# Stacks by halves in the prologue, and half head values ahead of the ranks in the last image

## What was changed

In the prologue ScalarE runs one small activation before its first real one. The stacks are made in halves, and the scores of the first four tiles wait only for both key halves and the first query half. The turns of the value weights, the turn of a bias and the first values, which stood in a row before and behind the scores, are put between the scores, in place of most filler matmuls. The two copies of the maxima rows go to ScalarE and VectorE instead of both to ScalarE.

In the last image the first half of heads 0 and 1 is computed before the second half of ln1 is turned; ScalarE takes the sum of the second half before VectorE makes its low part; the ranks of the image before move to another bank and stand behind the turn; VectorE computes the gates of the image before behind the low parts of heads 0 and 1, and no longer ahead of the head weights.

```diff
 # TensorE, image(last)
                 if last:
                     pe.wait_ge(A[1].drained, A[1].after(i - 1, "ln2", 1))
-                    keep_clock(bank_a[1], ident, 14)
-                if not first:
-                    rank(i - 1)
+                    keep_clock(bank_a[1], ident, 6)
+                    for hd in range(2):
+                        head_values_half(i, hd, 0)
                 turn_ln1(i, 1)
...
+                if last:
+                    rank(i - 1)
+                    head_values_half(i, 0, 1, range(2))
+                    head_sums(i)
+                    head_values_half(i, 0, 1, range(2, 3))
+                    head_values_half(i, 1, 1)
+                    pe.wait_ge(A[0].drained, A[0].after(i - 1, "rank"))
+                    keep_clock(bank_a[0], ident, 6)
 # TensorE, a new function
+            def head_values_half(i, hd, h, terms=range(3)):
+                s = S[hd % 2]
+                if h == 0:
+                    pe.wait_ge(s.drained, s.before(i, "vh", hd // 2))
+                pe.wait_ge(lnT_high, 2 * i + h + 1)
+                for n in terms:
+                    w, t = ((wv_hi, lnT_hi), (wv_lo, lnT_hi), (wv_hi, lnT_lo))[n]
+                    if n == 2:
+                        pe.wait_ge(lnT_low, 2 * i + h + 1)
+                    for r in range(2):
+                        dst, src = (a[:, r * HALF:(r + 1) * HALF].rearrange("c (k p) -> c k p", p=P)[:, :, h * (P // 2):(h + 1) * (P // 2)]
+                                    for a in (bank_s[hd % 2], t))
+                        last = mm(dst, w[:, hd * C:(hd + 1) * C], src, start=(n == 0), stop=(n == 2))
 # TensorE, prologue
-            turn_wv()
-            pe.wait_ge(consts_made, 3)
+            keep_clock(bank_c[1], ident, 5)
             for n in range(TILES):
                 first_scores_by_query(n)
-                keep_clock(bank_c[1], ident, 2)
-            pe.wait_ge(loaded["wv"], 48)
-            project_first_v()
+                if n in (1, 2):
+                    turn_wv(n - 1)
+                elif n == 3:
+                    turn_bp()
+                    keep_clock(bank_c[1], ident, 2)
+                elif n >= 4:
+                    project_first_v(n // 2 - 2, range(n % 2 * 2, n % 2 * 2 + 2))
+            pe.wait_ge(S[0].drained, S[0].after(0, "first", K - 1))
+            keep_clock(bank_s[0], ident, 3)
             max_rows(0)
 # ScalarE
+                nc.scalar.activation(warm[:], minus_half[:], ACT.Identity)
...
+                if last:
+                    high_ln1T(i, 0)
+                    sum_ln1T(i, 0)
+                    high_ln1T(i, 1)
+                    sum_last_half(i)
                     gate_exps(i - 1)
 # VectorE, image(last)
+                if last:
+                    pick_second(i - 1)
+                    dve.wait_ge(last_summed, 1)
+                    low_lnT(i, 1)
+                    dve.wait_ge(lnT_low, 2 * i + 2)
+                    dve.sem_inc(Cb[1].drained, 1)
                     keep_ranks(i - 1)
...
                 if last:
                     set_slots(i - 1)
-                    set_gates(i - 1)
...
                 low_head_values(i, 1)
+                if last:
+                    set_gates(i - 1)
 # VectorE, prologue
-            dve.wait_ge(qk_high, 2)
-            make_stacks(0)
+            first_high(0)
+            first_stack(q_stack, 0, 0)
+            first_stack(k_stack, STACK, 0)
+            first_high(1)
+            first_stack(k_stack, STACK, 1).then_inc(stack_step, 1)
+            first_stack(q_stack, 0, 1).then_inc(stack_step, 1)
```

More of the change, by code:

```diff
@@ L144, in conv_attn_moe_kernel @@
         minus_half = sb("minus_half", [P, TILES])
+        warm = sb("warm", [P, TILES])
         rstd = sb("rstd", [P, TILES])
@@ L249, in order_a @@
                     order += next_image(i + 1)
+                elif h == 0:
+                    order += [("rank", last - 1, 0)]
+                if i < last:
                     order += [("turned", i, 0)] * (h == 0) + [("xt", i + 1, 0)]
@@ L257, in order_s @@
             for i in range(IMAGES):
-                order += [("rank", i - 1, 0)] * (i > 0 and b == 0) + [("vh", i, k) for k in range(HEADS // 2)]
+                order += [("rank", i - 1, 0)] * (0 < i < IMAGES - 1 and b == 0) + [("vh", i, k) for k in range(HEADS // 2)]
                 if i + 1 < IMAGES:
@@ L275, in ranking @@
         def ranking(i):
-            return (A[0], bank_a[0]) if i == IMAGES - 1 else (S[0], bank_s[0])
-        stack_step, max_step = sem("stack_step"), sem("max_step")
+            return (A[0], bank_a[0]) if i >= IMAGES - 2 else (S[0], bank_s[0])
+        stack_step, max_step, last_summed = sem("stack_step"), sem("max_step"), sem("last_summed")
         norm_step, gate_step = sem("norm_step"), sem("gate_step")
@@ L509, in turn_ln1, with turn_wv, turn_bp @@
                 turn_half(bank_c[h], ln1, h).then_inc(Cb[h].filled, 1)
-            def turn_wv():
+            def turn_wv(h):
                 pe.wait_ge(loaded["turn"], 32)
[L513 to L517, removed]
+                pe.wait_ge(A[h].drained, A[h].before(0, "wv"))
+                for j in range(4):
+                    last = nc.tensor.transpose(bank_a[h][:, j * C:(j + 1) * C], wvD_s[:, 4 * h + j, :], ident)
+                last.then_inc(A[h].filled, 1)
+            def turn_bp():
                 pe.wait_ge(A[0].drained, A[0].before(0, "bp"))
@@ L521, in head_sums @@
             def head_sums(i):
-                for h in range(2):
-                    pe.wait_ge(Cb[h].drained, Cb[h].after(i, "ln1"))
+                pe.wait_ge(Cb[0].drained, Cb[0].after(i, "ln1"))
+                if i == IMAGES - 1:
+                    pe.wait_ge(last_summed, 1)
+                else:
+                    pe.wait_ge(Cb[1].drained, Cb[1].after(i, "ln1"))
                 for hd in range(HEADS):
@@ L545, in head_values @@
                 last.then_inc(s.filled, 1)
+            def head_values_half(i, hd, h, terms=range(3)):
[11 more added lines that the diff above has]
+                        last = mm(dst, w[:, hd * C:(hd + 1) * C], src, start=(n == 0), stop=(n == 2))
+                if h == 1 and terms.stop == 3:
+                    last.then_inc(s.filled, 1)
             def biases(i):
@@ L699, in image @@
                     project_v(i + 1, 0)
+                if not first and not last:
+                    rank(i - 1)
                 if last:
                     pe.wait_ge(A[1].drained, A[1].after(i - 1, "ln2", 1))
-                    keep_clock(bank_a[1], ident, 14)
-                if not first:
-                    rank(i - 1)
+                    keep_clock(bank_a[1], ident, 6)
+                    for hd in range(2):
+                        head_values_half(i, hd, 0)
                 turn_ln1(i, 1)
                 if last:
-                    keep_clock(bank_a[1], ident, 5)
+                    keep_clock(bank_a[1], ident, 3)
                 if not last:
@@ L712, in beside @@
                         scores_by_query(i + 1, n)
-                head_values(i, 0)
-                head_sums(i)
-                head_values(i, 1)
+                if last:
+                    rank(i - 1)
+                    head_values_half(i, 0, 1, range(2))
[4 more added lines that the diff above has]
+                    keep_clock(bank_a[0], ident, 6)
+                else:
+                    head_values(i, 0)
+                    head_sums(i)
+                    head_values(i, 1)
                 beside(0)
@@ L752, in image, with project_first_v @@
                     project_xt(i + 1)
-            def project_first_v():
-                for h in range(2):
+            def project_first_v(h, js):
+                if js.start == 0:
+                    pe.wait_ge(loaded["wv"], 48)
                     pe.wait_ge(Cb[h].drained, Cb[h].before(0, "v"))
-                    for j in range(4):
-                        n = 4 * h + j
-                        last = mm(bank_c[h][:, j * C:(j + 1) * C], xc[:, n * P:(n + 1) * P], wvT_s[:])
+                for j in js:
+                    n = 4 * h + j
+                    last = mm(bank_c[h][:, j * C:(j + 1) * C], xc[:, n * P:(n + 1) * P], wvT_s[:])
+                if js.stop == 4:
                     last.then_inc(Cb[h].filled, 1)
             def first_scores_by_query(n):
-                if n == 0:
-                    pe.wait_ge(stack_step, 1 + STACK_STEPS)
+                pe.wait_ge(stack_step, 2 + n // 4)
                 s = S[n % 2]
@@ L787, in _ @@
             project_xt(0)
-            turn_wv()
-            pe.wait_ge(consts_made, 3)
+            keep_clock(bank_c[1], ident, 5)
             for n in range(TILES):
                 first_scores_by_query(n)
-                keep_clock(bank_c[1], ident, 2)
-            pe.wait_ge(loaded["wv"], 48)
-            project_first_v()
+                if n in (1, 2):
[5 more added lines that the diff above has]
```

(76 more changed lines are left out.)

## The program it belongs to

```python
# x: (4, 128, 32, 32) f32, here four images of 128 channels x 1024 pixels
q, k, v = Wq @ x + bq, Wk @ x + bk, Wv @ x + bv          # 16, 16, 128 rows
x = gamma * (v @ softmax(q.T @ k / 4).T) + x             # spatial attention
t = tokens(x)                                            # 1024 tokens x 128 per image
h = layernorm(t) @ qkv_w + qkv_b                         # linear attention: 8 heads, raw reshape to (2, 8, 128, 1024)
q, v = h[:, 0], h[:, 1]
attn = einsum('bhdn,dr->bhrd', q, lunchbox) * scale      # only the sum of q over n, and of lunchbox over r, matters
res  = einsum('bhrd,bhdn->bhnd', attn, v)
t = t + res.reshape(...) @ proj_w + proj_b
# mixture of experts: 8 experts, hidden 341, each token goes to its two best
gates = normalised top-2 of softmax(layernorm(t) @ router_w.T)
t = t + sum over e of gates_e * (silu(f @ w1_e.T) * (f @ w3_e.T)) @ w2_e.T      # f = layernorm(t)
```

## The kernel as it stood

| what | us |
|---|---|
| median of three runs | 463.19 |
| profiled execution (span) | 455.4 (453.6) |
| TensorE busy / VectorE / ScalarE / GpSimd | 423.1 / 314.5 / 207.3 / 157.8 |
| first scores of the prologue on TensorE, start | 11.64 |
| first values (16 records on TensorE) | 21.91 to 23.86 |
| transposes of the maxima | 23.70 to 24.74 |
| last image: second half of ln1 turned | 246.06 to 246.72 |
| last image: head sums on TensorE | 249.77 to 251.69 |
| last image: the eight gate steps on VectorE | 249.67 to 251.38 |
| last image: first head value on ScalarE, start | 252.41 |
| TensorE, 285 to 310 | busy 24.11 of 25 |

### Its profile

One profiled execution on the slowest core, in us unless ns is written; L12 is line 12 of the kernel. 1 busy time (PEld: TensorE's weight loads), 2 busy tenths in 40 slices (PEclk: granted clock), 3 DMA queues, 4 the chain that ended last, 5 costly groups with the idle time before them and its releaser, 6 DMA issues.

```text
span 453.6 us, 9438 instructions
## 1 busy us (share of the span) xinstructions
PE 423.1 (93%) x2971; PEld 373.4 (82%) x2971; DVE 314.5 (69%) x840; ACT 207.3 (46%) x391; POOL 157.8 (35%) x163
## 2 busy tenths in 40 slices
PE   7999999999899999999999897999999999999984
PEld 5689667898676998677998796989999899997973
DVE  7865786665898467996758697788766656665642
ACT  4070532741523723424612743677555445554641
POOL 1011000001003355011463485446777734443440
PEclk9999979999999999899999999999999999999997
DMA  7082000010000020000120412114333222229325
GB/s 236 2 238 104 0 1 0 1 47 2 0 1 18 25 79 25 0 7 18 54 79 24 115 35 62 31 50 111 97 87 87 67 80 64 68 54 298 125 82 185
DMA packets 23622, 30.22 MB, mean 67 GB/s; under 512 B 5074, under 2 KB 16978, under 8 KB 23448
## 3 DMA queue, kind: packets, MB, share of 16 engines
q1 hardware_dynamic: 19256, 20.63, 15.8%
q0 software_dynamic: 4320, 8.99, 5.8%
HBM read 17.44 MB, written 12.16 MB: 65 GB/s over the span
## 4 chain that ended last, share of the span: by engine, by line
PE 59%; DVE 17%; POOL 8%; issue 7%; DMA 4%; ACT 4%; SPq 1%; POOLq 0%; DVEq 0%; ACTq 0%
PE bank_c L428 27%; PE bank_s L428 19%; PE bank_a L428 5%; POOL y_dram L1583 5%; DVE row_max_sb L1042 3%; PE bank_c L635 3%; POOL xs_dram L1538 2%; DVE values_sb L1108 2%; ACT probs_sb L868 2%; DVE ln_sb L1080 2%; DMA probs_sb<-xs_dram 2%; DMA values_sb<-y_dram 1%; DVE t_sb L1065 1%; PE bank_a L614 1%; PE bank_a L473 1%
## 5 line engine op out<-in xcount | busy, mean ns | idle before, releaser
L1538 POOL DMA_INDIRECT xs_dram<-ln_rows_sb,slots_sb x64 | 67.4, 1053 | 85.9 <-issue 56.7
L911 ACT ACTIVATE values_sb<-bank_s,g_head_sb 128x1024 fp32r<-128x1024 f32 x32 | 35.5, 1114 | 64.8 <-PE bank_s L428 53.6
L428 PE MATMUL bank_c<-v_ext_sb,probs_sb 128*128 128x129 f32 x512 | 61.4, 276 | 1.8 <-DVE t_sb L1065 1.6
L1583 POOL DMA_INDIRECT y_dram<-probs_sb x48 | 46.3, 965 | 45.2 <-ACT probs_sb L978 40.6
L428 PEld LDWEIGHTS bank_c<-v_ext_sb,probs_sb 128*128 128x128 f32 x512 | 59.4, 191 | 3.0 <-DVE t_sb L1065 1.2
L428 PE MATMUL bank_c<-values_sb,wp_hi_sb 128*128 128x256 f32 x256 | 53.8, 288 | 0.0
L428 PE MATMUL bank_s<-probs_sb,lnT_hi_sb 128*128 x142 | 51.2, 361 | 0.9 <-issue 0.9
L1528 POOL TENSOR_TENSOR rstd_sb<-var_eps_sb,minus_half_sb 128x4 f32<-128x4 f32 x16 | 16.5, 1029 | 100.5 <-DVE var_eps_sb L1074 100.5
L428 PEld LDWEIGHTS bank_c<-values_sb,wp_hi_sb 128*128 128x128 f32 x256 | 42.0, 188 | 5.3 <-issue 4.4
L428 PE MATMUL bank_s<-probs_sb,lnT_lo_sb 128*128 x142 | 45.4, 320 | 0.0
L428 PE MATMUL bank_s<-w_rest_sb,lnT_hi_sb 128*128 x142 | 45.2, 318 | 0.0
(11 more groups left out here) (226 smaller groups left out, 917.9 us busy)
## 6 DMA issues: line engine op xcount, KB each, us to landing
values_sb<-y_dram SPq DMA_DIRECT2D x16, 256.0 KB, 4.7
probs_sb<-xs_dram SPq DMA_DIRECT2D x48, 66.0 KB
w_rest_sb<-in_w_dram SPq DMA_DIRECT2D x1, 2728.0 KB, 13.1
xc_sb<-in_x_dram SPq DMA_DIRECT2D x4, 512.0 KB, 3.5
values_sb<-xs_dram SPq DMA_DIRECT2D x23, 66.0 KB, 2.0
xs_dram<-ln_rows_sb,slots_sb POOLq DMA_INDIRECT x64, 2.3
y_dram<-probs_sb POOLq DMA_INDIRECT x48
xs_dram<-pads_sb SPq DMA_DIRECT2D x1, 528.0 KB, 7.8
```

The lines of the kernel that those rows point to most:

```text
L428: return nc.tensor.matmul(bank, lhsT, rhs, start=start, stop=stop)
L911: nc.scalar.activation(vh_hi[:, hd % RING, :], bank_s[hd % 2][:, :], ACT.Copy, scale=g_head[:, hd:hd + 1]).then_inc(vh_high, 1)
L1538: G.indirect_dma_start(xs_dram, bass.IndirectOffsetOnAxis(ap=slots[:, i, k:k + 1], axis=0), ln2x(i)[:, k // TILES, k % TILES, :], None).th ...
L1583: G.indirect_dma_start(y_dram, bass.IndirectOffsetOnAxis(ap=x_rows[k][:, C:C + 1].bitcast(I32), axis=0), y_rows[k], None).then_inc(scatter ...
```

## Forecast, written ahead of the run

The prediction took queues other than TensorE's as the bound: VectorE's in the prologue, GpSimd's in the last image. Minus 1.9 and plus 3.2 made about 1.3 us more: 464 us, range 458.5 to 467.5.

## On the chip

Change in run time: +0.79%.

The changed kernel took 462.63 us (median of 26 runs, 457.93 to 469.63), the kernel before 459.02 us (median of 26 runs of its own, 453.69 to 467.17). The ratio is 1.0079, with a 95% interval of 1.0047 to 1.0111: the change costs 0.8%, about 3.6 us. The three runs known before the prediction had their median at 463.19, 4 us above that of the longer series. The profiled execution after has a span of 460.8 us against 453.6. Each ratio here is taken from the fast executions alone, those within 1.5% of the kernel's quickest, so it need not be the quotient of the two medians.

What follows compares the result with a forecast made beforehand.

Steps and rivals of the forecast that it cites:

- 1.9 us won in the prologue: Prologue: second scores start near 23.6 instead of 25.50 and the rest of the program follows, minus 1.9 us.
- 3.2 us lost in the last image: Last image: later gates delay GpSimd's scatters and the rstd behind them, plus 3.2 us.
- The sign: Whole kernel: about 1.3 us slower; chances 0.02 faster by over 2%, 0.95 within 2%, 0.03 slower by over 2%.
- the late scatters: Last image: gates end near 257.0, and GpSimd's scatters, which began at 253.80, start 3.2 us later.
- 1.6 from the first scores: Prologue: half casts and half stacks bring the first scores to about 10.0 instead of 11.64, 1.6 us.
- 0.3 from the rest: Prologue: values behind the scores and the two maxima copies side by side add 0.3 us of gain.
- VectorE's own pace: Prologue: VectorE taken as the bound, its eight row maxima following back to back for 10.32 us.
- The head values: Last image: first head values some 0.8 us sooner, lost in the wait for the rstd.
- The late rstd: Last image: the rstd behind the 16 scatters, ending at 279.74 before, ends 3.2 us later.
- The step that failed: Last image: scatters starting 3.2 us later end the rstd 3.2 us later.
- a clock term: TensorE's clock falls in three more 11.3 us slices with fewer fillers, 3.4 us each: about 474 us.

## Looking back

### Why the prediction was right in sign and short in size

The forecast was a small loss, 1.3 us more at 464 us, made of 1.9 us won in the prologue and 3.2 us lost in the last image. Measured were 462.63 us, inside the range, and a loss of 0.79% (0.47 to 1.11), about 3.6 us. The sign and the late scatters were right; the size was not, and the prologue's gain came in part another way than was said. That 464 lies so near 462.63 is luck: it was built on 463.19 us, the median of three runs of the kernel before, 4 us above the 459.02 us of the longer series, and this made up for the 2.3 us that the forecast loss was short.

**The main cause.** In the last image, moving the eight gate steps behind the low parts of two heads makes GpSimd start its 16 scatters late. Behind them in the same queue stands one rstd, the inverse deviations of a normalisation, that the critical path needs. It comes 2.9 us later (38.10 instead of 35.16 us behind the rstd of the first normalisation, ln1). TensorE then stands still for 6.30 us instead of 2.49, and its granted clock is at half from 283.5 to 290.4 us, from late in the wait into the work behind it, which costs another 2.4 us up to the first result scatter of the expert tiles. With the gates alone put back, both intervals returned to those of the kernel before (35.00 and 8.03 us). With the gates alone moved in the kernel before, the rstd was late, the wait was 5.02 us, the clock fell for 3.4 us, and all four runs took more than 462.5 us (median 468.06 against 457.8). And with the gates left late but the rstd put ahead of the last four scatters, the distance was 33.31 us and the ratio to the kernel before 0.9936 (0.9886 to 0.9986) instead of 1.0079. So the traces put the loss into the order of GpSimd's queue and the wait that it makes, and not into the half head values or the moved ranks, which that last kernel keeps.

**The prologue: won, a little less, and in part by luck.** Said was that the second scores start near 23.6 instead of 25.50, 1.9 us: 1.6 from the first scores and 0.3 from the rest. It was 23.86, 1.64 us. The first scores gave 1.2 us and not 1.6, for the half stacks took 0.75 us and not 0.65, and they could start at 10.46 and not at 10.0. The two copies of the maxima side by side and the values out of the way gave nothing where 0.3 us was said: from the last row maximum to the second scores it was 2.79 us and 2.80 before. In their place came 0.47 us that nobody had foretold. The prediction took the eight row maxima for VectorE's own pace, but before they started 1.30 us apart, in step with TensorE, which was busy without a break with scores and fillers; in the changed kernel the first four started 1.13 to 1.14 us apart. With the prologue alone in the kernel before, the third rstd of the program started at 86.61 instead of 88.21, so the gain of 1.6 us was still whole there.

**The head values: sooner, and worth nothing.** Said were 0.8 us. The first low part of a head started 1.0 us sooner against ln1's rstd (9.03 instead of 10.03 us behind it). As said, it was lost in the wait for GpSimd. With the rstd put ahead of the last four scatters the distance fell 1.85 us under that of the kernel before. Whether that is the worth of the sooner head values or only of the shorter queue isn't shown, since the kernel before was not run with that order.

**The late rstd: right in kind, a little high.** Said were 3.2 us, as the distance from the first scatter before, at 253.80, to the gates' new end, near 257.0. The gates ended at 256.47 and the first scatter started at 257.24. Against ln1's rstd it started 3.6 us later (13.90 instead of 10.27 us), and the rstd behind the scatters 2.9 us later, since the two scatters that ran long took 6.18 us together and not 6.89. Each of them runs beside one of VectorE's two subtractions of 2.99 to 3.06 us with two inputs in SBUF (260.71 to 263.70 before, and the scatter of 261.38 ended at 264.53). In all seven profiled executions both ended 0.82 to 0.84 us behind the end of the subtraction, so their length depends on where in it they start. The Trainium skill, "SBUF — State Buffer", section "SBUF: two separate sides", says that a VectorE instruction with two inputs in SBUF takes the port pair that VectorE and GpSimd share for its whole length, though only against a GpSimd operation that reads SBUF, and it tells of DMAs issued by GpSimd that stand still while VectorE runs in a two-port mode. The traces agree that the scatters are held: 0.96 us alone, 2.60 to 3.78 beside the subtraction. What in the scatter waits, they don't show.

**The step that failed: the clock behind the wait.** "Scatters that start 3.2 us later end it 3.2 us later" took the wait as idle time and no more. TensorE went from 2.49 to 6.30 us without work, and had 0.54 of its clock on average over 284 to 291 us. With 18 filler matmuls in that wait the rstd was as late as ever (38.14 us), the idle time was 2.26 us, the clock stayed full, and the way to the first result scatter was 8.03 instead of 10.45 us: 2.4 us. The Trainium skill, "TensorE: Matmul & The Clock Gate", section "HAM oscillation — how this bites in real kernels", says that a wait of TensorE that is long enough makes the work after it start at half rate. The traces agree: six executions have waits here of 1.48, 1.49, 2.26, 2.45, 2.49 (no fall) and 5.02 us (a fall), and the changed kernel 6.30 us (a fall). The prediction had a clock term only as its strongest way to a clearly slower time, put it down to fewer fillers, and priced three more slices with a lower clock at 10 us. It counted one such slice in the kernel before; the profile has three, at 56.7 to 68.0 (0.7), 181 to 193 (0.8) and in the last 11 us (0.7).

**The sum, mended.** 1.6 us won, 2.9 lost to the late rstd and 2.4 lost to the clock make 3.7 us, against 3.6 measured. That these agree so closely is in part chance, for two parts of the same sum miss their times: the prologue alone should have given a ratio of 0.9965 and gave 1.0013 (0.9971 to 1.0055), and the changed kernel with the gates put back should have given about 0.996 and gave 1.0042 (0.9998 to 1.0086).

**What isn't settled.** The spans of the two profiled executions differ by 7.2 us. Of these, 5.4 us are the last image. The longer fall of the clock in the first image (54.9 to 65.1 instead of 56.1 to 63.0) took back the prologue's gain. The other 2 us came behind the 58th result scatter: the last ones started another 0.6 us later, and the last of them took 3.85 instead of 2.23 us to land. Falls of the clock away from this wait came in every kernel, with different lengths. Whether the new prologue makes them more frequent isn't shown: its four other kernels had a mean clock of 0.970 to 0.973 over 46 runs, the kernel before 0.976 over 46, a difference about as large as its own uncertainty. By the fit it would be worth some 1.4 us, about what the prologue wins, so that the prologue's gain reaches the time isn't shown either.

### What to carry to other kernels

A step that is off one engine's critical path can be the gate of another engine's queue, and whatever else stands in that queue moves with it. Follow the queue to its last short instruction that the critical path needs, and put that one ahead before anything is moved later. And price a longer wait of TensorE twice, once for the wait and once for what the clock does behind it; fillers in the wait tell the two apart. Last, when an engine's instructions start evenly but further apart than they can (1.30 us here, 1.13 at best), look for the engine that sets the beat.

### What the runs showed of the hardware that was not expected

The same work cost 8.03 to 8.05 us in five executions and 10.45 and 9.57 in the two whose clock fell, so the clock's price could be read off one stretch to a few hundredths. The clock also fell in places with no long wait just before: for 6.8 us in the first image before, 10.2 in the changed kernel, 3.4 us at 118 in the one with the wait filled, and for 17 us from 12.4 in two executions. The same work does not settle how long: the changed kernel and the one with its prologue alone have nearly the same busy shares from 47 to 54 us, and their falls behind it lasted 10.2 and 6.8 us. The runs of one kernel spread by 3% (453.69 to 467.17), nearly four times the effect that was measured, and go with the mean clock.

The scatters of GpSimd and the two-input subtractions of VectorE held each other up. All 14 scatters that started 0.04 us or more into a subtraction ended 0.82 to 0.84 us behind it. Four that started within 0.03 us of a subtraction's start took 0.96 us as ever, and those subtractions took 3.04 to 3.06 us instead of 2.99.
